# Filtered leaky ReLU on images of 256 x 256: loading x, storing the result and loading f in smaller pieces

## The chip, the cores and the metric

One Trainium2 chip, all 8 cores. Each core works on 64 of the 512 channels, both images of each channel, with no traffic between cores. The metric is the device time of the slowest core, in microseconds (us).

## The reference

x is (2, 512, 256, 256) in float32. Per channel a sine of a linear function of the pixel's coordinates is added, then a bias; then the image is filtered up by 2 (12 taps, both directions), goes through a leaky ReLU with a gain, and is filtered down by 2 (12 taps, both directions):

```python
lin = jnp.einsum('oc,chw->ohw', W, coord) + b[:, None, None]
fourier = jnp.sin(lin)
x = x + fourier[None]
out = input + bias[None, :, None, None]
upf = up_filter * UP
out = _sep_upfirdn(out, upf, UP, 1, UP_PAD)
out = jax.nn.leaky_relu(out, NEG_SLOPE) * FLRELU_SCALE
out = _sep_upfirdn(out, down_filter, 1, DOWN, DOWN_PAD)
```

The result has the shape of x.

## The kernel before

Each core has an array x of shape (64, 2, 256, 256): channel c, image n. An image is numbered m = 2c + n, 0 to 127. On the chip it lies as 128 partitions x 2 row tiles x 256. The filters are products with banded matrices on TensorE (PE). For each image:

- GpSimd (POOL), L202 to L210: x_sum = x_raw + f_sb, where f_sb is sine plus bias of the channel. It waits for the x of the channel (x_loaded) and for f_made.
- PE: up_rows_first and up_rows_second (L377 to L384) make a_ps from x_sum; when the second is done a_made rises by one. up_cols (L386) makes y_ps from a_sb. down_rows (L411) makes p_ps from z in two halves, and down_cols (L418) the result from p_rows.
- ScalarE (ACT): leaky (L220) makes z from y_ps in two steps. copy_o (L227) copies the result of the image before to o_out and raises o_copied; it waits for the store that last used the buffer (o_stored).
- VectorE (DVE), L343 to L354: copy_a copies a_ps to a_sb, copy_p copies p_ps to p_rows in two halves. In between it makes f_sb two channels ahead: f_first(c+2) when m = 2c, f_second(c+2) when m = 2c+1.

f comes from sin(u+v) = sin u cos v + cos u sin v: the parts along a row lie in a DRAM tensor trig_dram, (2, 64, 256), written once at the start, and row [:, c, :] is spread over all 128 partitions into f_rows (2 buffers, c % 2), half q = 0 and half q = 1. f_first uses half 0, f_second half 1.

The order on each engine is that of the program. PE's is, for each m: up_rows_first(m+1), up_cols(m), up_rows_second(m+1), down_cols(m-1), down_rows(m) (L425 to L435). DVE's is, for each m: copy_a(m+1), then f_first or f_second of c+2, then copy_p(m, 0) and copy_p(m, 1). ACT's is leaky(m, 0), leaky(m, 1), copy_o(m-1).

All transfers are issued by SyncE (SP), on one queue and in program order; a wait of SP holds back all that stand behind. load_x(c) (L136) waits until x_summed shows the buffer of three channels before as read, load_f_rows(c) (L142) until f_made shows that f of channel c-2 is made, store(c) (L147) until both images of the channel are copied (o_copied). For each channel (L171 to L177) SP issues load_x(c+3), load_f_rows(c+3), store(c-1). There are 3 x buffers, 2 of f_rows and 2 of o_out. Each transfer adds 16 to its semaphore when it has landed. The first channel's x is loaded ahead of trig_dram's round trip at the start (L160 to L169).

Of the kernel before, what the change touches and what calls it, by code (L numbers as in the profile page):

```python
# [9 lines left out]
def filtered_lrelu_kernel(nc, x, W, b, bias, up_filter, down_filter, out):  # L10
# [4 lines left out]
    C, BATCH, H, WID = x.shape  # L15
    TAPS = up_filter.shape[0]
    P = 128
    assert BATCH == 2 and H == 2 * P and WID == 2 * P and TAPS == 12 and 2 * C <= P
    IMAGES = BATCH * C
# [22 lines left out]
    X_BUFFERS = 3  # L42
    SUMS = 3

    trig_dram = nc.dram_tensor("trig_dram", [2, C, WID], f32).ap()

    ctx = ExitStack()
    with ctx:
        def sb(name, shape, dt=f32):
            return ctx.enter_context(nc.sbuf_tensor(name, shape, dt))  # L50
# [4 lines left out]
        def sem(name):  # L55
            return ctx.enter_context(nc.semaphore(name))
# [24 lines left out]
        x_raw = [sb(f"x_raw{i}", [P, BATCH, HT, WID]) for i in range(X_BUFFERS)]  # L81
        f_rows = [sb(f"f_rows{i}", [P, 2, WID]) for i in range(2)]
        f_part = sb("f_part", [P, HT, WID])
        f_sb = [sb(f"f_sb{i}", [P, HT, WID]) for i in range(2)]
        o_out = [sb(f"o_out{i}", [P, BATCH, HT, WID]) for i in range(2)]
# [25 lines left out]
        f_rows_loaded = [sem(f"f_rows_loaded{i}") for i in range(2)]  # L111
        f_part_made = sem("f_part_made")
        f_made = sem("f_made")
        x_loaded = [sem(f"x_loaded{i}") for i in range(X_BUFFERS)]
        x_summed = sem("x_summed")
        a_half = sem("a_half")
        a_made = sem("a_made")
# [5 lines left out]
        p_copied = sem("p_copied")  # L123
        o_made = sem("o_made")
        o_copied = sem("o_copied")
        o_stored = [sem(f"o_stored{i}") for i in range(2)]

        def reached(eng, s, count):
            if count > 0:
                eng.wait_ge(s, count)  # L130
# [2 lines left out]

        @block.sync
        def _(sp):
            def load_x(c):  # L136

                reached(sp, x_summed, 2 * (c - X_BUFFERS) + 2)
                sp.dma_start(x_raw[c % X_BUFFERS][:, :, :, :].rearrange("p n t w -> p (n t) w"),
                             x[c, :, :, :].rearrange("n (t p) w -> p (n t) w", p=P)).then_inc(x_loaded[c % X_BUFFERS], 16)  # L140

            def load_f_rows(c):  # L142
                reached(sp, f_made, c - 1)
                sp.dma_start(f_rows[c % 2][:, :, :],
                             trig_dram[:, c, :].partition_broadcast(P)).then_inc(f_rows_loaded[c % 2], 16)

            def store(c):  # L147
                sp.wait_ge(o_copied, 2 * c + 2)
                sp.dma_start(out[c, :, :, :].rearrange("n (t p) w -> p (n t) w", p=P),
                             o_out[c % 2][:, :, :, :].rearrange("p n t w -> p (n t) w")).then_inc(o_stored[c % 2], 16)  # L150

            with nc.allow_non_contiguous_dma(reason="a few values per channel"):
                for q in range(2):
                    sp.dma_start(w_cols[q * C:(q + 1) * C, :], W).then_inc(cols_params_loaded, 16)  # L154
                sp.dma_start(up_taps[:, :], up_filter.partition_broadcast(P)).then_inc(up_taps_loaded, 16)
                sp.dma_start(w_wide[:, :, :], W.partition_broadcast(P)).then_inc(rows_params_loaded, 16)
                sp.dma_start(b_wide[:, :], b.partition_broadcast(P)).then_inc(rows_params_loaded, 16)
                sp.dma_start(bias_wide[:, :], bias.partition_broadcast(P)).then_inc(rows_params_loaded, 16)
                sp.dma_start(down_taps[:, :], down_filter.partition_broadcast(P)).then_inc(down_taps_loaded, 16)
            load_x(0)  # L160

            sp.wait_ge(trig_ready, 1)
            sp.dma_start(trig_dram[:, :, :].rearrange("q c w -> (q c) w"), trig[:, :]).then_inc(trig_saved, 16)
            sp.wait_ge(trig_saved, 16)
            load_f_rows(0)
            load_f_rows(1)
            for c in range(1, X_BUFFERS):
                load_x(c)
            load_f_rows(2)  # L169

            for c in range(C):  # L171
                if c + X_BUFFERS < C:
                    load_x(c + X_BUFFERS)
                if c + 3 < C:
                    load_f_rows(c + 3)
                if c >= 1:
                    store(c - 1)  # L177
            store(C - 1)
            sp.wait_ge(o_stored[0], 16 * ((C + 1) // 2))
            sp.wait_ge(o_stored[1], 16 * (C // 2))  # L180

        @block.gpsimd
        def _(pool):
            nc.gpsimd.iota(coord[:, :], pattern=[[1, WID]], base=0, channel_multiplier=0,
                           allow_small_or_imprecise_dtypes=True).then_inc(coords_made, 1)
            nc.gpsimd.iota(coord_rows[:, :], pattern=[[P, HT]], base=0, channel_multiplier=1,
                           allow_small_or_imprecise_dtypes=True).then_inc(coords_made, 1)

            nc.gpsimd.memset(up_ones[:, :], 0.0).then_inc(masks_made, 1)
            nc.gpsimd.memset(down_ones[:, :], 0.0).then_inc(masks_made, 1)  # L190
            pool.wait_ge(masks_made, 2)

            nc.gpsimd.affine_select(out=down_ones[:, :], in_=down_ones[:, :], compare_op=ALU.not_equal, fill=1.0,
                                    base=-13, pattern=[[1, 156]], channel_multiplier=-1).then_inc(masks_made, 1)
            for half in range(2):
                rows = slice(half * HALF, half * HALF + HALF)
                pool.wait_ge(masks_made, 3 + half)
                nc.gpsimd.affine_select(out=up_ones[rows, :], in_=up_ones[rows, :], compare_op=ALU.not_equal, fill=1.0,
                                        base=-11, pattern=[[1, 150]], channel_multiplier=-2).then_inc(masks_made, 1)
            pool.wait_ge(masks_made, 5)  # L200

            for m in range(IMAGES):  # L202
                c, n = divmod(m, BATCH)

                pool.wait_ge(x_loaded[c % X_BUFFERS], 16 * (c // X_BUFFERS) + 16)
                pool.wait_ge(f_made, c + 1)

                reached(pool, a_made, m - SUMS + 1)
                nc.gpsimd.tensor_tensor(x_sum[m % SUMS][:, :, :], x_raw[c % X_BUFFERS][:, n, :, :], f_sb[c % 2][:, :, :],  # L209
                                        ALU.add).then_inc(x_summed, 1)  # L210

        @block.scalar
        def _(act):
            act.wait_ge(angle_ready, 1)
            nc.scalar.activation(trig[:, :], angle[:, :], ACT.Sin).then_inc(trig_ready, 1)  # L215
            act.wait_ge(angle_rows_ready, 1)
            nc.scalar.activation(trig_rows[:, :, :, :].rearrange("p q t c -> p (q t c)"),  # L217
                                 angle_rows[:, :, :, :].rearrange("p q t c -> p (q t c)"), ACT.Sin).then_inc(trig_rows_ready, 1)

            def leaky(m, i):  # L220

                act.wait_ge(y_made, 2 * m + i + 1)
                reached(act, p_made, 2 * (m - 1))
                nc.scalar.activation(z[m % 2][:, 2 * i:2 * i + 2, :], y_ps[:, 2 * i:2 * i + 2, :], ACT.Prelu,  # L224
                                     scale=GAIN, alpha=SLOPE).then_inc(z_made, 1)

            def copy_o(m):  # L227
                c, n = divmod(m, BATCH)

                act.wait_ge(o_made, m + 1)  # L230
                reached(act, o_stored[c % 2], 16 * (c // 2))
                nc.scalar.copy(o_out[c % 2][:, n, :, :], p_ps[1][:, :, :]).then_inc(o_copied, 1)  # L232

            for m in range(IMAGES):
                leaky(m, 0)
                leaky(m, 1)
                if m >= 1:
                    copy_o(m - 1)
            copy_o(IMAGES - 1)

        @block.vector
        def _(dve):
# [63 lines left out]
                            step.then_inc(down_band_ready, 1)  # L306

            def f_first(c):
                dve.wait_ge(f_rows_loaded[c % 2], 16 * (c // 2) + 16)
                reached(dve, f_made, c)  # L310
                for t in range(HT):
                    last = nc.vector.tensor_scalar(f_part[:, t, :], f_rows[c % 2][:, 0, :], trig_rows[:, 0, t, c:c + 1],  # L312
                                                   bias_wide[:, c:c + 1], ALU.mult, ALU.add)
                last.then_inc(f_part_made, 1)
# [21 lines left out]
            band_of_up()  # L336
            dve.wait_ge(trig_rows_ready, 1)
            f_first(0)
            f_second(0)
            band_of_down()  # L340
            f_first(1)
            f_second(1)
            copy_a(0)  # L343
            for m in range(IMAGES):
                c, n = divmod(m, BATCH)
# [125 lines left out]
```

## Time and profile before

| | us |
|---|---|
| median of the 2 runs shown | 898.34 (896.76 to 899.91) |
| the profiled execution | 885.59 |
| its span, slowest core (4) | 884.1 |
| spans of the other cores | 852.8 to 879.8 |
| PE busy, core 4 | 804.4 (91%) |
| DVE, ACT, POOL busy | 440.0, 325.2, 161.7 |

The span runs from the first to the last instruction of the slowest core; the time of a run is 1.5 us longer. A profile is one execution. An engine's busy time includes pipelined work whose ends are modelled. The releaser of a wait is inferred from semaphores; "issue" stands where the engine waited for nothing that the profile shows. PEclk is the granted clock of TensorE as a share of the full one.

### The profile page before, as it was taken

What the parts mean: (1) busy time and instruction counts of PE and PEld (TensorE: products, weight loads), DVE (VectorE), ACT (ScalarE), POOL (GpSimd) and SP (SyncE); (2) the same over time, 40 slices, a digit from 0 to 9 for tenths busy, and PEclk for the clock granted to TensorE, in tenths of its full rate; (3) what the DMA queues carried; (4) which work ended last, traced back from release to release, by engine and by line L of the source; (5) the groups of instructions that cost most, each with busy time, mean ns of one, the idle gap of its engine ahead of it and who ended that gap; (6) DMA issues with size and microseconds to landing.
All of it is one profiled execution on the core that took longest, in us unless ns stands there. A gap on an engine that the chain in (4) does not pass through costs nothing.

```text
span 884.1 us, 42253 instructions; the slowest of 8 cores (852.8 to 884.1 us)
## 1 busy us (share of the span) xinstructions
PE 804.4 (91%) x18432; PEld 766.1 (87%) x18432; DVE 440.0 (50%) x683; ACT 325.2 (37%) x387; POOL 161.7 (18%) x139
## 2 busy tenths in 40 slices
PE   0698989999998999999998999999999999999997
PEld 0598988888898998989888888899989998999997
DVE  4554445554554554544554455445555545555552
ACT  0143333333433433434333343343434334343433
POOL 0221221221211211221221212212211221221120
PEclk9999999999999999999999999999999999999999
DMA  2544424344343434345344434343344344344311
GB/s 50 129 87 98 119 70 118 75 113 108 84 113 82 111 113 119 75 114 117 75 113 94 97 112 102 87 115 101 96 110 122 78 119 109 98 100 112 96 51 50
DMA packets 86196, 86.88 MB, mean 98 GB/s; under 512 B 3840, under 2 KB 86016, under 8 KB 86016
## 3 DMA queue, kind: packets, MB, share of 16 engines
q1 hardware_dynamic: 86016, 84.17, 37.7%
q8 instruction: 150, 2.46, 1.3%
q14 instruction: 30, 0.25, 0.1%
HBM read 50.48 MB, written 33.69 MB: 95 GB/s over the span
## 4 chain that ended last, share of the span: by engine, by line
PE 90%; issue 6%; DMA 2%; DVE 1%; ACT 1%; SPq 0%; DVEq 0%; ACTq 0%
PE p_ps L406 46%; PE y_ps L364 27%; PE a_ps L364 16%; DMA f_rows<-trig_dram 1%; DMA trig_dram<-trig 1%; ACT z L224 1%; DVE down_band L301 1%; DMA w_cols<-in_W_dram 0%; ACT o_out L232 0%; DVE f_part L312 0%; ACT L215 0%; DVE a_sb L329 0%; DVE f_sb L320 0%; DVE p_rows L334 0%; SPq L154 0%
## 5 line engine op out<-in xcount | busy, mean ns | idle before, releaser
L224 ACT ACTIVATE z<-y_ps 128x1024 f32<-128x1024 f32 x256 | 248.3, 1022 | 522.9 <-PE y_ps L364 522.9
L406 PE MATMUL p_ps<-down_band,z 128*64 128x67 f32 (+1 forms) x8192 | 295.0, 225 | 39.1 <-issue 37.1
L406 PEld LDWEIGHTS p_ps<-down_band,z 128*64 128x64 f32 x8192 | 273.3, 137 | 50.1 <-issue 45.3
L329 DVE COPY a_sb<-a_ps 128x1024 f32<-128x1024 f32 x128 | 156.8, 1225 | 298.6 <-PE a_ps L364 298.6
L209 POOL TENSOR_TENSOR x_sum<-x_raw,f_sb 128x512 f32<-128x512 f32 x128 | 159.8, 1270 | 692.5 <-DVE f_sb L320 692.5
L364 PE MATMUL y_ps<-up_band,a_sb 64*128 64x133 f32 (+1 forms) x4096 | 261.4, 277 | 0.0
L364 PEld LDWEIGHTS y_ps<-up_band,a_sb 64*128 64x128 f32 x4096 | 250.4, 188 | 0.4 <-issue 0.2
L334 DVE COPY p_rows<-p_ps 128x512 f32<-128x512 f32 x256 | 177.0, 692 | 125.7 <-PE p_ps L406 123.3
L364 PE MATMUL a_ps<-up_band,x_sum 64*128 64x138 f32 (+1 forms) x2048 | 178.8, 292 | 32.6 <-POOL x_sum L209 25.8
L364 PEld LDWEIGHTS a_ps<-up_band,x_sum 64*128 64x128 f32 x2048 | 142.4, 189 | 42.5 <-issue 33.7
L406 PE MATMUL p_ps<-down_band,p_rows 128*64 128x67 f32 (+1 forms) x4096 | 152.1, 226 | 3.9 <-issue 2.9
L406 PEld LDWEIGHTS p_ps<-down_band,p_rows 128*64 128x64 f32 x4096 | 133.4, 137 | 20.9 <-issue 4.7
L232 ACT COPY o_out<-p_ps 128x512 f32<-128x512 f32 x128 | 75.1, 587 | 19.5 <-PE p_ps L406 10.3
L320 DVE SCALAR_TENSOR_TENSOR f_sb<-f_rows,trig_rows,f_part 128x256 f32<-128x256 f32 x128 | 55.8, 478 | 0.2
L312 DVE TENSOR_SCALAR f_part<-f_rows,trig_rows,bias_wide 128x256 f32<-128x256 f32 x128 | 46.6, 407 | 1.5 <-DMA f_rows<-trig_dram 1.5
L301 DVE SCALAR_TENSOR_TENSOR down_band<-down_ones,down_taps,down_band 128x72 f32<-128x72 f32 x11 | 5.0, 453 | 1.1
L286 DVE SCALAR_TENSOR_TENSOR up_band<-up_ones,up_taps,up_band 128x138 f32<-128x138 f32 x11 | 4.0, 363 | 1.6 <-DVE up_band L286 0.5
L215 ACT ACT_TABLE_LOAD x1 | 1.3, 1283 | 6.6 <-DVE angle L255 6.6
L269 DVE SCALAR_TENSOR_TENSOR phase_rows<-w_wide,coord_rows,b_wide 128x64 f32<-128x64 f32 x2 | 0.5, 282 | 5.3 <-DMA bias_wide<-in_bias_dram 5.3
L217 ACT ACTIVATE trig_rows<-angle_rows 128x256 f32<-128x256 f32 x1 | 0.4, 416 | 6.7 <-DVE angle_rows L255 6.7
L264 DVE TENSOR_SCALAR phase<-coord,w_cols,cols_offset 128x256 f32<-128x256 f32 x1 | 0.4, 413 | 1.8 <-DMA w_cols<-in_W_dram 1.8
L258 DVE MEMSET cols_offset<- 64x1 f32 x2 | 0.1, 59 | 1.2 <-PEq L445 1.1
(27 smaller groups left out, 7.6 us busy)
## 6 DMA issues: line engine op xcount, KB each, us to landing
x_raw<-in_x_dram SPq DMA_DIRECT2D x64, 512.0 KB, 5.6
out_dram<-o_out SPq DMA_DIRECT2D x64, 512.0 KB, 3.5
f_rows<-trig_dram SPq DMA_DIRECT2D x64, 256.0 KB, 5.1
trig_dram<-trig SPq DMA_DIRECT2D x1, 128.0 KB, 6.3
w_wide<-in_W_dram SPq DMA_DIRECT2D x1, 64.0 KB, 4.9
w_cols<-in_W_dram SPq DMA_DIRECT2D x2, 0.5 KB, 2.0
b_wide<-in_b_dram SPq DMA_DIRECT2D x1, 32.0 KB, 6.9
bias_wide<-in_bias_dram SPq DMA_DIRECT2D x1, 32.0 KB, 7.8
```

The costliest lines, as they stand in the source:

```text
L209: nc.gpsimd.tensor_tensor(x_sum[m % SUMS][:, :, :], x_raw[c % X_BUFFERS][:, n, :, :], f_sb[c % 2][:, :, :], ALU.add).then_inc(x_summed, 1)
L215: nc.scalar.activation(trig[:, :], angle[:, :], ACT.Sin).then_inc(trig_ready, 1)
L224: nc.scalar.activation(z[m % 2][:, 2 * i:2 * i + 2, :], y_ps[:, 2 * i:2 * i + 2, :], ACT.Prelu, scale=GAIN, alpha=SLOPE).then_inc(z_made, 1)
L232: nc.scalar.copy(o_out[c % 2][:, n, :, :], p_ps[1][:, :, :]).then_inc(o_copied, 1)
L286: step = nc.vector.scalar_tensor_tensor(up_band[:, :], diagonal, up_taps[:, tap:tap + 1], up_band[:, :], ALU.mult, ALU.add)
L301: step = nc.vector.scalar_tensor_tensor(down_band[:, :], diagonal, down_taps[:, tap:tap + 1], down_band[:, :], ALU.mult, ALU.add)
L312: last = nc.vector.tensor_scalar(f_part[:, t, :], f_rows[c % 2][:, 0, :], trig_rows[:, 0, t, c:c + 1], bias_wide[:, c:c + 1], ALU.mult, AL ...
L320: last = nc.vector.scalar_tensor_tensor(f_sb[c % 2][:, t, :], f_rows[c % 2][:, 1, :], trig_rows[:, 1, t, c:c + 1], f_part[:, t, :], ALU.mu ...
L329: nc.vector.tensor_copy(a_sb[m % 2][:, :, :], a_ps[:, :, :]).then_inc(a_copied, 1)
L334: nc.vector.tensor_copy(p_rows[m % 2][:, 2 * i:2 * i + 2, :], p_ps[i][:, :, :]).then_inc(p_copied, 1)
L364: return nc.tensor.matmul(bank[:, lo:hi], data[rows, g // 2, cols], up_band[rows, start:start + hi - lo], start=first, stop=True, skip_gro ...
L406: last = nc.tensor.matmul(bank[half * HALF:(half + 1) * HALF, j, lo:hi], data[:, k, col:col + HALF], down_band[:, start:start + hi - lo], ...
```

## The change

x is loaded and the result stored by the image (256 KB) and not by the channel (512 KB). Each image's load and store has a semaphore of its own, and POOL and ACT wait for their image's. The rows of f are loaded by the half (128 KB): both halves of a channel add to one semaphore, and f_first waits for both (32 per channel). SP's order is new: for each image m = 2c + n, first half n of f of channel c+2, once a_made has reached m+1; then the store of image m-1; then the load of x for image m+6. At the start the halves of f(0), x of image 1, the halves of f(1) and the other x follow each other.

```diff
--- before.py
+++ after.py
@@ -111,7 +111,7 @@
         f_rows_loaded = [sem(f"f_rows_loaded{i}") for i in range(2)]
         f_part_made = sem("f_part_made")
         f_made = sem("f_made")
-        x_loaded = [sem(f"x_loaded{i}") for i in range(X_BUFFERS)]
+        x_loaded = [[sem(f"x_loaded{i}_{n}") for n in range(BATCH)] for i in range(X_BUFFERS)]
         x_summed = sem("x_summed")
         a_half = sem("a_half")
         a_made = sem("a_made")
@@ -123,7 +123,7 @@
         p_copied = sem("p_copied")
         o_made = sem("o_made")
         o_copied = sem("o_copied")
-        o_stored = [sem(f"o_stored{i}") for i in range(2)]
+        o_stored = [[sem(f"o_stored{i}_{n}") for n in range(BATCH)] for i in range(2)]
 
         def reached(eng, s, count):
             if count > 0:
@@ -133,21 +133,26 @@
 
         @block.sync
         def _(sp):
-            def load_x(c):
-
-                reached(sp, x_summed, 2 * (c - X_BUFFERS) + 2)
-                sp.dma_start(x_raw[c % X_BUFFERS][:, :, :, :].rearrange("p n t w -> p (n t) w"),
-                             x[c, :, :, :].rearrange("n (t p) w -> p (n t) w", p=P)).then_inc(x_loaded[c % X_BUFFERS], 16)
-
-            def load_f_rows(c):
+            def load_x(m):
+                c, n = divmod(m, BATCH)
+
+
+                reached(sp, x_summed, m - BATCH * X_BUFFERS + 1)
+                sp.dma_start(x_raw[c % X_BUFFERS][:, n, :, :],
+                             x[c, n, :, :].rearrange("(t p) w -> p t w", p=P)).then_inc(x_loaded[c % X_BUFFERS][n], 16)
+
+            def load_f_rows(c, q):
+
                 reached(sp, f_made, c - 1)
-                sp.dma_start(f_rows[c % 2][:, :, :],
-                             trig_dram[:, c, :].partition_broadcast(P)).then_inc(f_rows_loaded[c % 2], 16)
-
-            def store(c):
-                sp.wait_ge(o_copied, 2 * c + 2)
-                sp.dma_start(out[c, :, :, :].rearrange("n (t p) w -> p (n t) w", p=P),
-                             o_out[c % 2][:, :, :, :].rearrange("p n t w -> p (n t) w")).then_inc(o_stored[c % 2], 16)
+                sp.dma_start(f_rows[c % 2][:, q, :],
+                             trig_dram[q, c, :].partition_broadcast(P)).then_inc(f_rows_loaded[c % 2], 16)
+
+            def store(m):
+                c, n = divmod(m, BATCH)
+
+                sp.wait_ge(o_copied, m + 1)
+                sp.dma_start(out[c, n, :, :].rearrange("(t p) w -> p t w", p=P),
+                             o_out[c % 2][:, n, :, :]).then_inc(o_stored[c % 2][n], 16)
 
             with nc.allow_non_contiguous_dma(reason="a few values per channel"):
                 for q in range(2):
@@ -162,22 +167,29 @@
             sp.wait_ge(trig_ready, 1)
             sp.dma_start(trig_dram[:, :, :].rearrange("q c w -> (q c) w"), trig[:, :]).then_inc(trig_saved, 16)
             sp.wait_ge(trig_saved, 16)
-            load_f_rows(0)
-            load_f_rows(1)
-            for c in range(1, X_BUFFERS):
-                load_x(c)
-            load_f_rows(2)
-
-            for c in range(C):
-                if c + X_BUFFERS < C:
-                    load_x(c + X_BUFFERS)
-                if c + 3 < C:
-                    load_f_rows(c + 3)
-                if c >= 1:
-                    store(c - 1)
-            store(C - 1)
-            sp.wait_ge(o_stored[0], 16 * ((C + 1) // 2))
-            sp.wait_ge(o_stored[1], 16 * (C // 2))
+            for q in range(2):
+                load_f_rows(0, q)
+            load_x(1)
+            for q in range(2):
+                load_f_rows(1, q)
+            for m in range(2, BATCH * X_BUFFERS):
+                load_x(m)
+
+
+
+            for m in range(IMAGES):
+                c, n = divmod(m, BATCH)
+                if c + 2 < C:
+                    sp.wait_ge(a_made, m + 1)
+                    load_f_rows(c + 2, n)
+                if m >= 1:
+                    store(m - 1)
+                if m + BATCH * X_BUFFERS < IMAGES:
+                    load_x(m + BATCH * X_BUFFERS)
+            store(IMAGES - 1)
+            for n in range(BATCH):
+                sp.wait_ge(o_stored[0][n], 16 * ((C + 1) // 2))
+                sp.wait_ge(o_stored[1][n], 16 * (C // 2))
 
         @block.gpsimd
         def _(pool):
@@ -202,7 +214,7 @@
             for m in range(IMAGES):
                 c, n = divmod(m, BATCH)
 
-                pool.wait_ge(x_loaded[c % X_BUFFERS], 16 * (c // X_BUFFERS) + 16)
+                pool.wait_ge(x_loaded[c % X_BUFFERS][n], 16 * (c // X_BUFFERS) + 16)
                 pool.wait_ge(f_made, c + 1)
 
                 reached(pool, a_made, m - SUMS + 1)
@@ -228,7 +240,7 @@
                 c, n = divmod(m, BATCH)
 
                 act.wait_ge(o_made, m + 1)
-                reached(act, o_stored[c % 2], 16 * (c // 2))
+                reached(act, o_stored[c % 2][n], 16 * (c // 2))
                 nc.scalar.copy(o_out[c % 2][:, n, :, :], p_ps[1][:, :, :]).then_inc(o_copied, 1)
 
             for m in range(IMAGES):
@@ -306,7 +318,7 @@
                             step.then_inc(down_band_ready, 1)
 
             def f_first(c):
-                dve.wait_ge(f_rows_loaded[c % 2], 16 * (c // 2) + 16)
+                dve.wait_ge(f_rows_loaded[c % 2], 32 * (c // 2) + 32)
                 reached(dve, f_made, c)
                 for t in range(HT):
                     last = nc.vector.tensor_scalar(f_part[:, t, :], f_rows[c % 2][:, 0, :], trig_rows[:, 0, t, c:c + 1],
```

## Rows read from the trace of the kernel before

**Rows 1.** The page: span, and part 1, busy time and instructions of each engine.
```profile
span 884.1 us, 42253 instructions; the slowest of 8 cores (852.8 to 884.1 us)
...
PE 804.4 (91%) x18432; PEld 766.1 (87%) x18432; DVE 440.0 (50%) x683; ACT 325.2 (37%) x387; POOL 161.7 (18%) x139
```

**Rows 2.** The list of waits: engine line waited for: us in total, times, longest us.
```profile
POOL x_sum L209 <- DVE f_sb L320: 692.5, 64, 21.0
...
PE p_ps L406 <- issue: 40.0, 41, 2.3
...
DVE f_part L312 <- DMA f_rows<-trig_dram: 1.5, 1, 1.5
```

**Rows 3.** Timeline, one pair: start us, us, engine, line, what, xcount [idle before].
```profile
399.77 1.22 DVE L329 COPY a_sb<-a_ps 128x1024 f32<-128x1024 f32 x1 [2.29 <-PE a_ps L364]
...
400.85 0.59 ACT L232 COPY o_out<-p_ps 128x512 f32<-128x512 f32 x1
400.91 0.73 DVE L312 TENSOR_SCALAR f_part<-f_rows,trig_rows,bias_wide 128x256 f32<-128x256 f32 x2
401.50 0.38 SPq L149 DMA_DIRECT2D out_dram<-o_out  x1
...
401.97 0.46 SPq L139 DMA_DIRECT2D x_raw<-in_x_dram  x1
...
402.68 0.73 PE L364 MATMUL a_ps<-up_band,x_sum 64*128 64x133 f32 x8
402.93 0.69 DVE L334 COPY p_rows<-p_ps 128x512 f32<-128x512 f32 x1 [0.41 <-PE p_ps L406]
...
403.25 2.01 PE L364 MATMUL y_ps<-up_band,a_sb 64*128 64x133 f32 x32
...
405.65 1.18 PE L406 MATMUL p_ps<-down_band,p_rows 128*64 128x67 f32 x32
405.91 1.22 DVE L329 COPY a_sb<-a_ps 128x1024 f32<-128x1024 f32 x1 [2.29 <-PE a_ps L364]
...
408.32 1.44 DVE L334 COPY p_rows<-p_ps 128x512 f32<-128x512 f32 x2 [0.39 <-issue]
```

**Rows 4.** The list of waits of SP, which issues the transfers.
```profile
SPq L148 <- ACT o_out L232: 392.5, 64, 11.8
```

**Rows 5.** The page, part 6: KB each, median us to landing; f from 45 to 250 us.
```profile
f_rows<-trig_dram SPq DMA_DIRECT2D x64, 256.0 KB, 5.1
...
w_cols<-in_W_dram SPq DMA_DIRECT2D x2, 0.5 KB, 2.0
...
DMA to landing us min/median/max: 4.4/5.5/7.3
```

**Rows 6.** The start: the chain in order of time, and DVE's timeline.
```profile
14.73 7.66 DMA f_rows<-trig_dram
...
22.48 0.73 DVE L312 TENSOR_SCALAR f_part<-f_rows,trig_rows,bias_wide 128x256 f32<-128x256 f32 x2 [1.52 <-DMA f_rows<-trig_dram]
```

**Rows 7.** The chain in order of time: from DVE's copy of a_ps to PE.
```profile
33.27 0.14 issue
```

**Rows 8.** Stretches: us; busy of PE, PEld, DVE, ACT, POOL; PEclk; DMA share; GB/s.
```profile
402.00:407.00 5.00, 5.00 (x117) 4.80 (x115) 2.30 (x3) 1.96 (x3) 0.00 (x0) 1.00 0.72 209
405.00:406.00 1.00, 1.00 (x25) 0.87 (x23) 0.09 (x1) 1.00 (x2) 0.00 (x0) 1.00 1.11 324
409.00:414.00 5.00, 4.98 (x112) 4.68 (x111) 2.38 (x5) 2.52 (x3) 1.63 (x2) 1.00 0.57 56
```

**Rows 9.** Timeline at the end: the last copy of a result.
```profile
880.21 0.59 ACT L232 COPY o_out<-p_ps 128x512 f32<-128x512 f32 x1 [3.65 <-PE p_ps L406]
```

**Rows 10.** Timeline of PE after two pauses.
```profile
33.41 1.27 PE L364 MATMUL a_ps<-up_band,x_sum 64*128 64x133 f32 x8 [4.95 <-DVE a_sb L329]
...
34.44 3.85 PE L364 MATMUL y_ps<-up_band,a_sb 64*128 64x133 f32 x32
...
121.55 1.78 PE L406 MATMUL p_ps<-down_band,z 128*64 128x70 f32 x51 [2.29 <-issue]
```

## Prediction

> **What bounds the kernel now.** I read the page's totals first [rows 1]: PE is busy 91% of the span, DVE 50%, ACT 37% and POOL 18%. So anything that shortens transfers alone is worth little; what counts is whether PE waits. The list of waits [rows 2] says where it does: 40.0 us in 41 pauses inside the down products that nothing in the trace explains ("issue"), and PE has no comparable wait for an engine in a steady pair of images. The only wait of DVE for a transfer of f is 1.5 us, once, at the start.
>
> Then I read one pair of images, m = 2c (even) and m = 2c+1, in the timeline [rows 3]. One image takes 6.14 us when nothing pauses PE (the copies of a_ps start at 399.77 and again at 405.91). PE's order within it: down_cols, down_rows, up_rows_first, up_cols, up_rows_second. The reader should follow DVE here: copy_a at 399.77, f_part of channel c+2 at 400.91 (0.73 us for its two instructions), then the two copies of p_rows, the second from 402.93. It ends at 403.62, and PE asks for them only at 405.65: DVE has about 2.0 us to spare before PE notices.
>
> Last, SP [rows 3, 4]. It spends 392.5 us waiting for o_out, and what stands behind in its program waits with it. The store goes at 401.50, right after ACT's copy of image 2c-1 ends at 401.44, and the x load 0.47 us behind it. The rows of f have long been there: f_rows for channel c+3 is asked for a pair ahead, right after f_second.
>
> **The change, part by part.**
>
> *x and out by the image.* 64 loads and 64 stores of 512 KB become 128 each of 256 KB. SP issues 128 more transfers at 0.38 to 0.46 us [rows 3], and f 64 more: under 90 us of SP time, below SP's waits of 392.5 us [rows 4], so nothing by itself. POOL and ACT wait for their own image only. Neither gains: POOL already stands 692.5 us for f_sb [rows 2], so x has long landed when it starts. Three channels of x buffers, 3 x 12.28 = 37 us of work, hide each load; without them up to one landing of x, about as long as f's 5.1 [rows 5], would show per channel.
>
> *The rows of f.* This decides. f_first(c+2) still waits for both halves (count 32 per channel), and DVE runs it at m = 2c, between copy_a(2c+1) and copy_p(2c,0). But the second half is now asked for by SP at m = 2c+1, and in SP's order stand before it: the wait for a_made(2c+2), and ahead of that store(2c-1), which waits for o_copied = 2c, and load_x(2c+6). Before, all of f was out a pair earlier. So the new chain is: a_sb of 2c+1 can be copied at 399.77; ACT's copy of image 2c-1 ends at 401.44; store issued 401.50, x at 401.97, second half of f at about 402.43 (0.46 us per issue). It lands L later. DVE meanwhile stands at f_first, where before it began at 400.91. Behind it on DVE are f_first itself, both copies of p_rows, and copy_a(2c+2).
>
> With landing at 402.43 + L, PE's down_cols(2c) can start 0.09 (landing at 14.73 + 7.66 = 22.39 to DVE at 22.48, [rows 6]), 0.73 (f_first), 1.44 (two copies in a row, at 408.32) and 0.14 (from DVE's end to PE's first product, [rows 7]) later, 2.40 us in all: at 404.83 + L. PE wants to start at 405.65. So the stall is S = L - 0.8 us per pair. It does not buy itself back: SP's chain hangs on down_cols(2c-1), which PE only runs after a_made(2c+2), so the next pair starts from the same offsets and stalls again. copy_a(2c+2) is late too, but up_cols(2c+2) comes 4 us after down_cols(2c), so only one stall counts per pair. f_second(c+2) and POOL's two sums (2.5 us) have that slack as well. It happens for channels 2 to 63, 62 times.
>
> *What is L?* No row shows a 128 KB piece of f, nor one behind two others. From below: the smallest transfer, 0.5 KB, lands in 2.0 us [rows 5], so L is at least 2.0 and S at least 1.2: 74 us. From above: whole f took at most 7.3 us in [rows 5], S 6.5: 403 us. Between: the median of whole f is 5.1 [rows 5]; half of what lies above 2.0 gives 3.55 for half of it alone. Ahead of it lie 512 KB (the store and the load, 256 KB each). In [rows 8] a store and a load of 512 KB each moved within 402 to 407, at 209 GB/s, so the 524 kB of the new pair of transfers, begun at about 402.1, end near 404.6. On free engines the piece of f would begin about 1 us after its issue (half of the fixed 2.0), at 403.4: strictly behind the others it is 1.2 us later, L = 4.75; sharing engines that are 0.72 busy [rows 8], 0.72 x 1.2 = 0.86 later, L = 4.4. I take 4.4, the nearer to whole f's own landings. S = 3.6, times 62 = 223 us.
>
> The page "DMA: Bandwidth & Descriptors" of the Trainium skill (Anatomy of one DMA) fits a transfer as about 2.0 us plus its bytes at 436 GB/s. An estimate from that page puts the 655 kB of all three at 3.5 us after the store's issue, L = 2.6, S = 1.8, 112 us; this is a fit for the other issuing path, and [rows 5] has whole f well above it (2.6 by the fit, 5.1 measured), so the trace does not agree with it for this broadcast.
>
> *PE's pauses.* 40.0 us in 41 pauses, all in down products [rows 2]. A pause in down_rows(2c) now falls ahead of the stall and is swallowed by it; one in down_rows(2c+1) is not. So half: -20 us. Bounds 0 and -40.
>
> *Start and end.* f_first(0) waits 1.52 us for rows that landed 7.66 us after issue among other transfers [rows 6]; with x(1) and f(1) behind it they should land earlier: -1.5 at most, as DVE is busy to 20.96. At the end the last store is half as large: 3.3 us from the last copy's end at 880.80 to the span's end [rows 1, 9], against 2.0 for the smallest transfer; half of the difference is -0.6.
>
> Sum: 884.1 - 1.5 - 0.6 - 20 + 223 = 1,085 us of span. The profiled execution took 885.6, 1.5 more than its span; the two runs shown have a median of 898.3, 12.7 above that. I take that surplus for more pauses of the same kind and let half remain: 1,085 + 1.5 + 6.5 = 1,093 us.
>
> **The rivals.**
>
> *A, the forecast*: half of f arrives 3.4 to 5.6 us after issue, S 2.6 to 4.8, about 1,030 to 1,170 us. 0.52.
>
> *B, the three transfers overlap well.* At 324 GB/s, the best microsecond of [rows 8], 655 kB take 2.0 us, and with the fixed 2.0 f lands 4.0 after the store's issue: L = 3.1, S = 2.3, 143 us, so 1,013. Against it: the five microseconds around it average 209. The page's rule named above would give 982. Both together 0.20.
>
> *C, half of f costs as much as the whole.* All 128 partitions read one row of 1 KB of trig_dram; where the row and not the bytes sets the pace, L = 5.1 + 1.2 = 6.3, S = 5.5, 341 us, 1,211. For it: f alone moved only 56 GB/s over 409 to 414 [rows 8]. 0.11.
>
> *D, the stall slows PE itself.* After its pause of 4.95 us at the start, PE's first eight a_ps products took 1.27 us (0.73 at 402.68) and the 32 of y_ps 3.85 (2.01 at 403.25) [rows 3, 10], about the ratio of the two levels of its clock; after a pause of 2.29 us, 51 down products took 1.78, the full pace. S = 3.6 lies between. If PE dropped in each pair as it did there, it would lose 0.54 + 1.84 = 2.4 us a time, 148 us more: 1,241. 0.12. "TensorE: Matmul & The Clock Gate" of the Trainium skill (The HAM clock gate) says the array falls to half rate when it has been idle and needs sustained work to get back, which speaks for this rival; no row of a steady pair can show it.
>
> *E, not slower.* The stall stays below what smaller transfers give back. All 40 us of pauses gone, plus 2.1 at the ends and 18 for the band of 2%, allow 60 us over 62 pairs: S under 1.0, L under 1.8 us. The mechanism would be that the smaller pieces leave the DMA engines free at the moment of the last one, so that it lands almost at its fixed time, and that PE's pauses come from those bulk transfers. Then about 885 to 900. Against it: the smallest transfer takes 2.0 [rows 5]. 0.05.
>
> **How the numbers follow.** About 2% is what can be told from no change here. A to D all end more than 2% slower, 0.95; E holds 0.03 within 2% and 0.02 faster. The range leaves out E and nearly all of D and takes in B and C's 1,211: 980 to 1,215 us. The predicted time is A's, 1,093; A's own range is 1,030 to 1,170.
>
> **What would show it.** In the profile after: a wait of DVE for f_rows of 62 times some 5.9 us (402.43 + L against 400.91), in the list of waits; PE waiting for DVE's p_rows 60 times, 3.6 us each, in down_cols of even images only; a period of 12.28 + 3.6 = 15.9 us per pair; PE's unexplained pauses about half; PE's share near 74%; L read directly from the landing times of f, some 4.4 us for the second half. If DVE does not wait for f, the reading of SP's order is wrong; if it waits and PE doesn't, the 2.0 us of slack is; if y_ps products take over 2.01 us after the stall, D is at work.

## The result and the profile after

| | before | after |
|---|---|---|
| median of the runs shown with the result, us | 894.43 (887.09 to 904.81, 10 runs) | 1177.98 (1135.66 to 1199.97, 11 runs) |
| profiled execution, span of the slowest core | 884.1 | 1189.1 |
| spans of the other cores | 852.8 to 879.8 | 1116.8 to 1187.7 |
| PE busy | 804.4 (91%) | 895.4 (75%) |

The change makes the kernel slower: ratio 1.275, 95% interval 1.266 to 1.285. The ratio leaves out the executions in which some cores ran some per cent longer than the others at a lower granted clock; the medians hold them, which is why the two medians alone give 1.32, and the profiled execution after (1,190.6 us) is one of them. The forecast was 1,093 us with a range of 980 to 1,215.

The page after, its span and engines [rows 1]:

```profile
span 1189.1 us, 42758 instructions; the slowest of 8 cores (1116.8 to 1189.1 us)
## 1 busy us (share of the span) xinstructions
PE 895.4 (75%) x18432; PEld 861.7 (72%) x18432; DVE 428.9 (36%) x683; ACT 325.7 (27%) x387; POOL 161.8 (14%) x139
```

PE's instructions are as many as before, yet it is busy 91.0 us longer. So this is not waiting alone: part of the work itself became slower. The list of waits after (waited for: us in total, times, longest) [rows 2]:

```profile
DVE f_part L324 <- DMA f_rows<-trig_dram: 428.7, 63, 9.0
ACT o_out L244 <- PE p_ps L418: 309.3, 64, 7.5
...
PE p_ps L418 <- DVE p_rows L346: 250.9, 62, 6.4
...
PE p_ps L418 <- issue: 7.6, 6, 3.1
```

The forecast asked for DVE waiting for f_rows, and for PE waiting for p_rows some 60 times, 3.6 us each. PE does so 62 times, 4.05 us each. The unexplained pauses of 40.0 us in the down products are down to 7.6. One pair of images in the timeline (start, length, engine, line, what, xcount, idle before) [rows 3]:

```profile
409.01 0.59 ACT L244 COPY o_out<-p_ps 128x512 f32<-128x512 f32 x1
409.66 0.38 SPq L154 DMA_DIRECT2D out_dram<-o_out  x1
410.13 0.42 SPq L141 DMA_DIRECT2D x_raw<-in_x_dram  x1
410.71 0.38 SPq L147 DMA_DIRECT2D f_rows<-trig_dram  x1
...
416.14 0.73 DVE L324 TENSOR_SCALAR f_part<-f_rows,trig_rows,bias_wide 128x256 f32<-128x256 f32 x2 [6.99 <-DMA f_rows<-trig_dram]
416.79 1.28 DVE L346 COPY p_rows<-p_ps 128x512 f32<-128x512 f32 x2
...
418.22 2.10 PE L418 MATMUL p_ps<-down_band,p_rows 128*64 128x67 f32 x32 [3.21 <-DVE p_rows L346]
...
420.07 2.81 PE L418 MATMUL p_ps<-down_band,z 128*64 128x67 f32 x64
```

Read it from the top: ACT's copy ends at 409.60; the store, the load of x and the second half of f go out in that order; f lands at 416.05 (5.3 us after its issue), f_part and two copies of p_rows follow, and PE starts down_cols at 418.22 after 3.21 us of nothing. Then its 32 products take 2.10 us where [rows 3] has 1.18 for the same 32. The windows say why (us; busy of PE, PEld, DVE, ACT, POOL; granted clock; DMA share; GB/s):

```profile
418.20:419.90 1.70, 1.68 (x30) 1.70 (x32) 1.70 (x3) 0.00 (x0) 0.00 (x0) 0.50 0.00 0
420.00:422.80 2.80, 2.80 (x70) 2.74 (x67) 0.69 (x1) 0.59 (x1) 2.50 (x2) 0.72 0.34 99
423.00:426.00 3.00, 3.00 (x54) 2.87 (x54) 0.69 (x1) 0.91 (x1) 0.00 (x0) 1.00 0.45 106
```

The granted clock is 0.50, the lower of TensorE's two levels (1.2 GHz), right after the stall, and 1.00 again in the row from 423.00.

### The profile page after: what moved, and what is told of

The parts are those of the page before. It is cut to its first block, busy times and chain, and to the rows that moved or that the text cites. A ratio compares the mean times of both kernels' runs of the same rounds, so it can differ in the third digit from the quotient of the medians.

```text
span 1189.1 us, 42758 instructions; the slowest of 8 cores (1116.8 to 1189.1 us)
## 1 busy us (share of the span) xinstructions
PE 895.4 (75%) x18432; PEld 861.7 (72%) x18432; DVE 428.9 (36%) x683; ACT 325.7 (27%) x387; POOL 161.8 (14%) x139
## 4 chain that ended last, share of the span: by engine, by line
PE 38%; DMA 28%; issue 11%; ACT 10%; DVE 7%; SPq 5%; DVEq 1%; ACTq 0%
DMA f_rows<-trig_dram 27%; PE p_ps L418 26%; PE y_ps L376 8%; ACT z L236 7%; DVE p_rows L346 4%; PE a_ps L376 4%; ACT o_out L244 3%; SPq L141 3%; SPq L154 2%; DVE f_part L324 1%; DVEq L130 1%; DVE down_band L313 0%; DMA trig_dram<-trig 0%; ACTq L130 0%; SPq L130 0%
## 5 line engine op out<-in xcount | busy, mean ns | idle before, releaser
L418 PE MATMUL p_ps<-down_band,p_rows 128*64 128x67 f32 (+1 forms) x4096 | 196.8, 264 | 251.1 <-DVE p_rows L346 250.9
L418 PEld LDWEIGHTS p_ps<-down_band,p_rows 128*64 128x64 f32 x4096 | 177.4, 171 | 269.7 <-issue 261.5
L418 PE MATMUL p_ps<-down_band,z 128*64 128x67 f32 (+1 forms) x8192 | 342.8, 251 | 8.7 <-issue 7.6
L418 PEld LDWEIGHTS p_ps<-down_band,z 128*64 128x64 f32 x8192 | 330.1, 163 | 13.1 <-issue 10.3
L346 DVE COPY p_rows<-p_ps 128x512 f32<-128x512 f32 x256 | 170.8, 688 | 163.6 <-PE p_ps L418 163.6
L227 ACT ACT_TABLE_LOAD x1 | 1.3, 1283 | 6.5 <-DVE angle L267 6.5
```

Source lines behind the costliest of these rows:

```text
L346: nc.vector.tensor_copy(p_rows[m % 2][:, 2 * i:2 * i + 2, :], p_ps[i][:, :, :]).then_inc(p_copied, 1)
L418: last = nc.tensor.matmul(bank[half * HALF:(half + 1) * HALF, j, lo:hi], data[:, k, col:col + HALF], down_band[:, start:start + hi - lo], ...
```

## Experiments

Line numbers below are those of each kernel. "Pauses" are all waits of PE for "issue" in the list of waits, summed per core; before they are 41.8 us on the slowest core and 18.6 to 41.8 over the eight.

**after_again**: the changed kernel once more, no edit. Its cores lie closer together than those of the first profile, so it is the better one to compare with before.

> The changed kernel as it is, for a second profile. Theory: in steady pairs the same parts as in the first profile: PE waits 62 times for p_rows, 4.0 us each (about 250 us), PE's busy time is about 90 us above that of before through products at half pace after the longer stalls, its unexplained pauses under 12 us. Time 1,130 to 1,195 us.

1,146.7 us, beside runs of before with a median of 890.0.

```profile
span 1145.2 us, 42758 instructions; the slowest of 8 cores (1099.1 to 1145.2 us)
...
PE 883.0 (77%) x18432; PEld 849.2 (74%) x18432; DVE 428.7 (37%) x683; ACT 325.6 (28%) x387; POOL 161.8 (14%) x139
```

PE waits 226.6 us, 63 times, for p_rows: 3.6 us each, a little below what was expected here. PE is busy 78.6 us longer than before, its pauses are 4.7. The parts add up: 884.1 + 226.6 + 78.6 - 37.1 (41.8 to 4.7) = 1,152 for a span of 1,145.2; f_first(0), which starts 3.7 us earlier than before (18.78 against 22.48), accounts for half of the rest. For the first profile: 884.1 + 250.9 + 91.0 - 33.3 = 1,193 for 1,189.1.

Where is PE slower? Its groups of products, in before and then in this run (busy us, mean ns of one product, idle time before):

```profile
L406 PE MATMUL p_ps<-down_band,z 128*64 128x67 f32 (+1 forms) x8192 | 295.0, 225 | 39.1 <-issue 37.1
L364 PE MATMUL y_ps<-up_band,a_sb 64*128 64x133 f32 (+1 forms) x4096 | 261.4, 277 | 0.0
L406 PE MATMUL p_ps<-down_band,p_rows 128*64 128x67 f32 (+1 forms) x4096 | 152.1, 226 | 3.9 <-issue 2.9
```

```profile
L418 PE MATMUL p_ps<-down_band,p_rows 128*64 128x67 f32 (+1 forms) x4096 | 187.6, 257 | 226.6 <-DVE p_rows L346 226.6
L418 PE MATMUL p_ps<-down_band,z 128*64 128x67 f32 (+1 forms) x8192 | 339.7, 249 | 4.1 <-issue 3.6
L376 PE MATMUL y_ps<-up_band,a_sb 64*128 64x133 f32 (+1 forms) x4096 | 260.6, 277 | 0.0
```

Down_cols (from p_rows) gained 35.5 us and down_rows (from z) 44.7; up_cols (y_ps) gained nothing. So the slow spell lies in the 96 down products right behind the stall. Three stalls of nearly one length show that it does not always come, and that it can begin after down_cols is done:

```profile
205.66 1.37 PE L418 MATMUL p_ps<-down_band,p_rows 128*64 128x67 f32 x32 [2.45 <-DVE p_rows L346]
206.75 3.62 PE L418 MATMUL p_ps<-down_band,z 128*64 128x67 f32 x64
...
221.84 1.18 PE L418 MATMUL p_ps<-down_band,p_rows 128*64 128x67 f32 x32 [2.37 <-DVE p_rows L346]
222.82 2.25 PE L418 MATMUL p_ps<-down_band,z 128*64 128x67 f32 x64
```

The first pair of rows takes 4.7 us for its 96 products, the second 3.2, the full pace; a third stall, of 2.41 us at 189.40, is followed by 2.09 and 2.87 us. Over all eight cores, by the length of the stall, counted from 50 us of the span on: after how many the 32 products of down_cols took over 1.6 us, and after how many all 96 took over 4 us:

| stall, us | stalls | down_cols slow | any of the 96 slow | mean of the 96, us |
|---|---|---|---|---|
| under 2.0 | 4 | 0 | 0 | 3.30 |
| 2.0 to 2.5 | 78 | 7 | 42 | 4.04 |
| 2.5 to 3.0 | 105 | 34 | 82 | 4.37 |
| 3.0 to 3.4 | 92 | 43 | 81 | 4.50 |
| 3.4 to 3.8 | 59 | 42 | 57 | 4.60 |
| over 3.8 | 150 | 150 | 150 | 5.15 |

Whoever looks at down_cols alone misses about a third of the slow spells. Of the 507 groups of down products without a stall ahead none took over 4 us. On the slowest core 51 of 62 stalls were followed by one, about 1.5 us of busy time each (78.6 / 51); in the first profile 58 of 61, 1.6 us each.

**both_early**: both halves of f at the even image.

```diff
-                if c + 2 < C:
+                if c + 2 < C and n == 0:
                     sp.wait_ge(a_made, m + 1)
-                    load_f_rows(c + 2, n)
+                    for q in range(2):
+                        load_f_rows(c + 2, q)
```

> The changed kernel, but SP asks for both halves of f of channel c+2 at the even image, where the first half stood; all else stays. Theory (the second half's place in SP's order is the whole loss): DVE's wait for f_rows goes from 428.7 us to under 60, PE's wait for p_rows in down_cols (250.9 us) to under 10, the granted clock to 0.99 or more, and the time to 875 to 900 us. Rival (the smaller pieces of x and out, with twice the issues, cost the time): it stays above 1,100 us.

Median 891.6 us, ratio to before 1.012 (1.002 to 1.021). From the list of waits:

```profile
DVE f_part L325 <- DMA f_rows<-trig_dram: 105.1, 62, 5.8
...
PE p_ps L419 <- issue: 24.9, 18, 4.6
```

DVE still waits 105.1 us where under 60 was expected, 1.7 us each, but that lies in its 2.0 us of slack: PE's wait for p_rows is 2.4 us in all, and the clock is 0.988 or more on every core. The second half's place makes the loss, all but the 0.2 to 2.1% that are left with the smaller pieces of x and out still in. The rival is out. Nothing is gained either: pauses are 23 to 39 us a core.

**own_event** and **own_event_again**: SP's order of the change kept, a semaphore for each half.

```diff
-                dve.wait_ge(f_rows_loaded[c % 2], 32 * (c // 2) + 32)
+                dve.wait_ge(f_rows_loaded[c % 2][0], 16 * (c // 2) + 16)
 ...
             def f_second(c):
+                dve.wait_ge(f_rows_loaded[c % 2][1], 16 * (c // 2) + 16)
                 dve.wait_ge(f_part_made, c + 1)
```

> The changed kernel with SP's order untouched, but each half of f has a semaphore of its own: f_first waits for the first half, f_second for the second. Theory: the second half lands about 5.3 us after its issue near 402.4, some 0.7 us after f_second could start (407.05 in the timeline of before), the first half about as late for f_first; both delays lie in DVE's 2.0 us of slack. DVE waits about 1 us per image for f, PE under 20 us in all for p_rows, time 880 to 910 us. Rival (the late place alone costs it, whoever waits): above 1,000 us.

> The run with an event for each half of f once more, with more rounds, for the size of its gain and for a second profile. If the first look holds: ratio to before 0.96 to 0.98, PE's unexplained pauses 8 to 16 us a core where before has 19 to 42. If it was chance: ratio 0.99 to 1.01.

Not shown are the lines that make the second semaphore. Median 857.3 us, ratio 0.973 (0.959 to 0.987); again 870.6, ratio 0.979 (0.970 to 0.987). From the first run's list of waits:

```profile
DVE f_part L324 <- DMA f_rows<-trig_dram: 17.9, 12, 3.4
DVE f_sb L333 <- DMA f_rows<-trig_dram: 16.5, 18, 2.3
PE p_ps L419 <- issue: 12.4, 15, 2.6
```

The second half is now needed only by f_second, an image later. The stall is gone, and DVE waits less for f than the 1 us per image expected: 34.4 us in all, 64.2 in the second run. The kernel is faster than before, by 1.3 to 4.1% and 1.3 to 3.0%; the first expectation, 880 to 910 us, missed that. What is gained is the pauses: 3.8 to 16.0 us a core, and 11.6 to 25.2 in the second run, where 8 to 16 were expected.

**f_ahead**, **f_between** and **f_only**: how the landing depends on what is queued ahead. The first two move the second half of f, the third takes the kernel before (x and out whole) and makes only the change of f.

```diff
-                if c + 2 < C:
+                if c + 2 < C and n == 0:
                     sp.wait_ge(a_made, m + 1)
-                    load_f_rows(c + 2, n)
+                    load_f_rows(c + 2, 0)
+                if m >= 1:
+                    sp.wait_ge(o_copied, m)
+                if c + 2 < C and n == 0:
+                    sp.wait_ge(a_made, m + 2)
+                    load_f_rows(c + 2, 1)
                 if m >= 1:
                     store(m - 1)
```

That is f_ahead. f_between has no wait for o_copied of its own there, and the store ahead of the last three added lines. f_only, on the kernel before (not shown are the start, load_f_rows by the half, and f_first's wait for 32 per channel):

```diff
+            for m in range(IMAGES):
+                c, n = divmod(m, BATCH)
+                if c + 2 < C:
+                    sp.wait_ge(a_made, m + 1)
+                    load_f_rows(c + 2, n)
+                if n == 0 and c >= 1:
+                    store(c - 1)
+                if n == 0 and c + X_BUFFERS < C:
+                    load_x(c + X_BUFFERS)
```

> The changed kernel, but the second half of f is issued ahead of the store and the load that stood before it, after the same wait for o_copied. It goes out at the offset of 401.50, 0.9 us earlier and with nothing of SP's ahead of it. If the queue made it slow (forecast): it lands 3.6 us after issue, the stall is 3.6 - 1.7 = 1.9 us a pair, the clock falls in few pairs, time about 970 to 1,010 us. If half of f costs as much as the whole because all partitions read one row (rival C): it lands after about 5 us, stall 3.3, clock falls in about half of the pairs, time 1,080 to 1,130 us.

> The changed kernel, but the second half of f stands behind the store and ahead of the load of x: 256 KB ahead of it and no longer 512. It is issued near the offset of 401.97. If landing grows with what SP has queued ahead of it (4.1 us with nothing ahead, 5.3 with both): about 4.7 us, stall 4.7 - 1.2 = 3.5 us a pair, 215 us, PE's busy time 50 to 80 us above before's as the clock falls in some two thirds of the pairs, time 1,080 to 1,140 us. If only the 0.9 us of earlier issue counted and not the queue: 5.3 - 1.2 = 4.1 us, as with the change, 1,140 to 1,180.

> The kernel before (x and out by the channel, 512 KB) with the halves of f in their new places: only this part of the change. Theory: the loss is all there and larger, as 1 MB in place of 0.5 MB lies ahead of the second half. If landing grows with what is queued ahead: about 6.5 to 7 us, stall near 6, PE slow after each, time 1,280 to 1,360 us. If landing doesn't depend on the queue: about 5.3 us as now, time 1,130 to 1,190. Rival (x and out by the image cost the time): about 895 us.

PE's wait for p_rows, from the three lists of waits in this order:

```profile
PE p_ps L423 <- DVE p_rows L351: 132.8, 63, 5.0
```

```profile
PE p_ps L421 <- DVE p_rows L349: 191.0, 63, 6.2
```

```profile
PE p_ps L408 <- DVE p_rows L336: 334.5, 62, 8.6
```

These are the slowest cores. The landing of the second half can be read from the trace as well: from SP's issue of it to the moment at which DVE's wait for it ends, a mean of 62 channels on each core. Landings and stalls by core:

| ahead of the second half | mean landing, us | mean stall, us | PE busy above before, slowest core | time of that run, us |
|---|---|---|---|---|
| nothing (f_ahead) | 3.9 to 4.0 | 1.9 to 2.1 | 25.3 | 1,001.9 |
| 256 KB (f_between) | 4.1 on four cores, 4.6 to 4.7 on four | 2.6, and 3.1 | 63.2 | 1,100.8 (1,125.6, median of three) |
| 512 KB (the change) | 4.0 to 4.6, first profile 4.3 to 5.1 | 3.1 to 3.7, first profile 3.3 to 4.1 | 78.6 and 91.0 | 1,146.7 and 1,190.6 |
| 1 MB (f_only) | 4.8 to 5.0 on six cores, 6.2 and 6.4 on two | 4.0 to 4.1, and 5.4 and 5.6 | 113.1 | 1,286.4 (1,303.4, median of two) |

From nothing to 1 MB ahead the landing grows, by about 1 us on six cores and by over 2 us on the two that make f_only's time; the steps between overlap from core to core. Those two have spans of 1,283 and 1,285 us, the six 1,175 to 1,188. Six cores thus lie where a landing that doesn't depend on the queue was expected (1,130 to 1,190), two where a growing one was; what sets the two apart no run shows. f_only does show that the loss is in the change of f: with x and out whole it is larger on every core (1,175 us or more, against 1,099 to 1,145 in after_again), not smaller. f_ahead's and f_between's times lie in the range forecast for each (970 to 1,010 and 1,080 to 1,140 us); f_between's stall is 3.1 us or less where 3.5 was expected. Rival C is out: in f_ahead, with nothing ahead, half of f lands in 3.9 to 4.0 us, though the store goes out 0.4 us behind it, and not in about 5.

**x_out_only**: x and out by the image, f whole, as in the kernel before.

```diff
                 if m >= 1:
                     store(m - 1)
                 if m + BATCH * X_BUFFERS < IMAGES:
                     load_x(m + BATCH * X_BUFFERS)
+                if n == 1 and c + 4 < C:
+                    load_f_rows(c + 4)
```

> The changed kernel with x and out by the image, but f whole (256 KB), asked for a pair ahead right after f_second as in the kernel before: only this part of the change. Theory: no stall; the clock at 0.99 or more. If the smaller x and out pieces are what cut PE's pauses in the run with an event for each half (6 to 14 us in place of 18 to 40): pauses under 15 us, ratio to before 0.96 to 0.98. If it is rather the spread-out halves of f: pauses as before, ratio 0.99 to 1.01.

Median 901.5, ratio 1.013 (1.002 to 1.024). No stall, but both expectations missed: the pauses grew, to 27 to 52 us a core, and the clock is 0.977 on the slowest core, where 0.99 was expected.

```profile
PE p_ps L416 <- issue: 35.7, 26, 3.4
...
PE y_ps L374 <- issue: 8.7, 7, 4.4
PE a_ps L374 <- issue: 7.8, 5, 3.8
```

Here the 256 KB of f go out right behind a store and a load, 768 KB together; in the kernel before f goes out alone. A pair here, and the one issue of before:

```profile
400.42 0.38 SPq L153 DMA_DIRECT2D out_dram<-o_out  x1
400.89 0.42 SPq L141 DMA_DIRECT2D x_raw<-in_x_dram  x1
401.40 0.48 SPq L146 DMA_DIRECT2D f_rows<-trig_dram  x1
```

```profile
408.00 0.36 SPq L144 DMA_DIRECT2D f_rows<-trig_dram  x1
```

So two things changed, and the run doesn't tell which of them raised the pauses; it does show that smaller pieces of x and out are not enough for a gain.

**no_x_loads** and **no_f_loads**: the kernel before without its loads of x behind the first three channels, or of f behind the first two. The later channels compute with old x or old f. One execution each.

> The kernel before without its x loads behind the first three channels (the later channels compute with old x; 31 MB of 84 MB of traffic are left out, and the SP issues with them); all stores and loads of f stay. If PE's unexplained pauses (18 to 40 us by core) come from bulk transfers that hold up something PE needs: they fall under 12 us on every core and the time goes to 850 to 870 us. If they are PE's own: they stay above 18 us and the time at 880 or more.

> The kernel before without its loads of f behind the first two channels (the later ones use the old rows of f; 16 MB of 84 MB of traffic left out); x and out stay, 1 MB at each even image. If PE's pauses follow the bytes in bursts of x and out: still 15 to 35 us a core, time 870 to 890. If it is the broadcast of f, slow for its size, that holds PE's instructions up: under 12 us a core and 845 to 860 us, as much as without 31 MB of x loads (4 to 17 us there).

```profile
span 849.9 us, 42131 instructions; the slowest of 8 cores (834.1 to 849.9 us)
```

```profile
span 841.7 us, 42129 instructions; the slowest of 8 cores (832.4 to 841.7 us)
```

851.4 us without x, 843.3 without f; pauses 5.5 to 16.7 and 3.5 to 9.7 us a core. Without x five cores stay above the 12 us expected. So PE's pauses do come with transfers, and the 16 MB of f weigh at least as much as the 31 MB of x. What PE waits for in them no row names. The profile's page lists a queue of instructions among those of the DMA engines; that its fetches are what comes late is a guess that no run tests.

**f_own_only**: the kernel before, with halves of f at each image and a semaphore for each; x and out whole.

> The kernel before with f by the half, each with its own event, half n at image 2c+n; x and out stay whole, 1 MB at each even image. The second half then stands behind 1 MB and lands 6 to 6.5 us after issue near 402.9, 2 us after f_second could start: DVE waits 60 to 130 us for it, of which its slack hides most; PE waits up to 30 us for p_rows. If the smaller x and out are needed for the gain: ratio 0.99 to 1.04, pauses 20 us or more. If the spread-out halves of f alone make it: ratio 0.97 to 0.99.

Median 875.7, ratio 0.973 (0.964 to 0.982): the time expected if the halves of f alone make the gain. DVE waits 109.0 us for the second half, as expected, and its slack hides all but 8.9 us of PE's wait. The pauses are 15.3 to 23.9 us on the six cores with spans under 861 us and 34.9 and 38.3 on the other two, against 18.6 to 41.8 before. The gain is as large as own_event's, so the smaller pieces of x and out are not needed for it; the halves of f, spread over two images, are enough.

**spread**: own_event, its semaphore for each half kept, with SP's three transfers set apart within each image; f is asked for an image earlier, so half 0 of f(2) goes out at the start.

```diff
+            load_f_rows(2, 0)
 ...
-                if c + 2 < C:
-                    sp.wait_ge(a_made, m + 1)
-                    load_f_rows(c + 2, n)
+                if m + 1 < IMAGES and (m + 1) // BATCH + 2 < C:
+                    sp.wait_ge(a_made, m + 2)
+                    load_f_rows((m + 1) // BATCH + 2, (m + 1) % BATCH)
                 if m >= 1:
                     store(m - 1)
                 if m + BATCH * X_BUFFERS < IMAGES:
+                    sp.wait_ge(a_half, m + 3)
                     load_x(m + BATCH * X_BUFFERS)
```

> The same with SP's transfers set apart in each image: half of f for the next image once a_made has reached m+2, the store at its old offset 1.9 us behind it, the load of x once the next a_half is there, about 3.5 us behind. Amounts are the same. If what counts for PE's pauses is how much stands in the queue at once: pauses under 8 us a core, DVE's 34 us of waits for f gone, ratio 0.95 to 0.97. If evenness by the image is already all of it: as the run above, within 1%.

Median 847.2, ratio 0.954 (0.950 to 0.959): faster than both kernels. One image of its timeline, SP's transfers about 2 us apart, and its waits:

```profile
403.90 0.33 SPq L147 DMA_DIRECT2D f_rows<-trig_dram  x1
...
405.68 0.38 SPq L154 DMA_DIRECT2D out_dram<-o_out  x1
...
407.73 0.37 SPq L141 DMA_DIRECT2D x_raw<-in_x_dram  x1
...
410.04 0.33 SPq L147 DMA_DIRECT2D f_rows<-trig_dram  x1
```

```profile
PE p_ps L421 <- issue: 11.6, 17, 3.6
...
DVE f_sb L335 <- DMA f_rows<-trig_dram: 1.4, 1, 1.4
```

Pauses are 7.5 to 12.4 us a core, where under 8 was expected, and DVE's waits for f are gone. Of the 39 us between the slowest cores' spans (884.1 and 845.0) the pauses make 29. As all cores are now alike (837.1 to 845.0 us), the slowest gains most.

## Why the prediction was right, and where it was off

**SP's order** was read rightly. The second half stands behind store(2c-1) and load_x(2c+6), and its lateness becomes a stall of PE in down_cols of the even images, 62 or 63 times. Only its place and the count of 32 matter: both_early and own_event each take one of them away, and the stall goes with it.

**DVE's slack of 2.0 us** held: 105 us of DVE waits in both_early and 109 in f_own_only cost PE 2.4 and 8.9 us. So did **the step that the stall does not buy itself back**: every pair pays.

**S came out well, its parts less so.** Forecast were L = 4.4 and S = 3.6; on the slowest core the second profile has a landing of 4.6 and a stall of 3.65, the first 5.1 and 4.06. So S is about L - 1.0 and not L - 0.8: from the landing at 416.05 to PE's start at 418.22 it is 2.17 us and not 2.40 (the two copies take 1.28 us here, where 1.44 was read at 408.32), and SP issues f 1.05 us behind the store and not 0.93. The two errors cancel, which is luck. Half of f with nothing ahead lands in 3.9 to 4.0 us (forecast 3.55), and the 512 KB ahead add 0.6 to 1.1 on the slowest cores (forecast 0.85). Rival B (S = 2.3) is not borne out: no core of either profile has a mean stall under 3.1. Nor does the estimate from the fit in "DMA: Bandwidth & Descriptors" of the Trainium skill (Anatomy of one DMA), S = 1.8, agree with that.

**The step that failed is the clock.** The sum had no term for it; rival D, with 0.12, had the mechanism, with a slow spell after every stall at 2.4 us each, 148 us. Forecast A's stall and D's slow spells came together: slow spells followed 51 of 62 stalls on the slowest core of the second profile and 58 of 61 on that of the first, and PE's busy time grew by 78.6 and 91.0 us. D was off in place and size: it took its price from a_ps and y_ps products and named y_ps over 2.01 us as its sign, but y_ps kept its pace (261.4 us before, 260.6 after); the spell fell on the down products and cost 1.5 to 1.6 us. The rows told of a pause of 2.29 us without a fall and of one of 4.95 with PE slow behind it; S = 3.6 between them should have counted for half or more, and of the stalls of 3.4 to 3.8 us 57 of 59 were followed by a slow spell. "TensorE: Matmul & The Clock Gate" of the Trainium skill (The HAM clock gate) says that an idle array falls to half rate; the row of 0.50 agrees.

**PE's pauses** fell further than forecast: by 33 and 37 us and not by 20. In f_only they are 0.0 to 0.3 us on every core. A pause in any image seems to be absorbed, not only in the even ones; whether it is hidden under the stall or does not arise because PE runs slower was not tried.

**Start and end**: f_first(0) began at 21.51 in place of 22.48, 1.0 us of the 1.5 allowed, and at 18.78 in the second profile.

**Why the number was near all the same.** The second profile's execution took 1,146.7 us, 54 more than forecast. The missing clock term alone is 78.6; it was offset by pauses 17 us lower than forecast and by the 6.5 us that the forecast had added for more of them. So part of the nearness is luck.

**Rival E** had a right half: PE's pauses do come with the transfers, but the runs that cut them changed the halves and the place of f; the size of x and out showed no gain of its own, and it took another change to bring that out. It was part of the least likely case, and lower pauses are most of what makes spread 4.6% faster.

## What to carry to other kernels

When a transfer is split, look at which wait covers its last piece, and follow the issuing engine's program order from that piece backwards: one count for two halves makes the consumer wait for the later one, behind everything queued ahead. A stall on TensorE is to be priced with what it does to the clock: here stalls of 3.6 to 4.05 us on average cost about a third as much again as they lasted (78.6 on 226.6 us, 91.0 on 250.9). And a semaphore for each half of f gained 2.1 to 2.7%; with the same traffic set apart in time too (f, store, load 2 us apart) it was 4.6% in all. Smaller pieces of x and out showed no gain of their own.

## What the runs showed that was not expected

- In after_again TensorE was slow somewhere in the 96 down products after 42 of 78 stalls of 2.0 to 2.5 us, 82 of 105 of 2.5 to 3.0 us and all 150 above 3.8 us; a spell cost about 1.5 us.
- Half of f, 128 KB, one row spread over all partitions, lands in 3.5 us (median of spread), while 256 KB of out in own_event take 2.2.
- Taking away 16 MB of f loads cut PE's pauses more (to 3.5 to 9.7 us a core) than taking away 31 MB of x (5.5 to 16.7), in one execution each.
- x and out by the image with f whole behind them raised the pauses, to 27 to 52 us a core, at the same total of bytes.
- In one execution of one kernel (f_only) the same piece of f landed in 4.8 to 5.0 us on six cores and in 6.2 and 6.4 on two.
